# Four orders for the moving columns of an attention kernel's matmuls

**Trace summary.** One profiled execution on the slowest core, in us unless ns is written; L12 is line 12 of the kernel. 1 busy time (PEld: TensorE's weight loads), 2 busy tenths in 40 slices (PEclk: granted clock), 3 DMA queues, 4 the chain that ended last, 5 costly groups with the idle time before them and its releaser, 6 DMA issues.

```text
span 2122.3 us, 29216 instructions
## 1 busy us (share of the span) xinstructions
PE 2116.4 (100%) x9323; PEld 1750.0 (82%) x9323; DVE 1624.2 (77%) x3692; ACT 783.0 (37%) x1408; POOL 621.6 (29%) x400
## 2 busy tenths in 40 slices
PE   9999999999999999999999999999999999999999
PEld 7888888888888888888888888888888888888887
DVE  5777787876878867888777877778877787777855
ACT  5252332524334243342433424234242332523321
POOL 2330424304243141421404224042240423304222
PEclk9999999999999999999999999999999999999999
DMA  5323323233323324133332333323333323233211
GB/s 164 80 80 80 93 77 70 79 94 85 87 52 86 93 81 98 40 99 79 98 80 51 108 59 99 80 59 99 77 82 80 79 80 79 79 80 96 63 40 60
DMA packets 211420, 172.07 MB, mean 81 GB/s; under 512 B 7417, under 2 KB 200193, under 8 KB 203265
## 3 DMA queue, kind: packets, MB, share of 16 engines
q1 hardware_dynamic: 211168, 171.08, 31.7%
q10 hardware_dynamic: 160, 0.14, 0.0%
HBM read 137.63 MB, written 33.55 MB: 81 GB/s over the span
## 4 chain that ended last, share of the span: by engine, by line
PE 100%; DVE 0%; ACT 0%; issue 0%; DVEq 0%; POOL 0%; POOLq 0%
PE work L922 22%; PE work L924 22%; PE work L923 22%; PE o_ps L922 11%; PE o_ps L924 11%; PE o_ps L923 11%; PE o_ps L1055 1%; PE work L965 0%; PE work L1069 0%; DVE res L798 0%; PE work L1062 0%; PE o_ps L1034 0%; DVE v_lo L745 0%; ACT v_hi L454 0%; DVEq L72 0%
## 5 line engine op out<-in xcount | busy, mean ns | idle before, releaser
L834 DVE TENSOR_TENSOR prob<-e_sb,prob 128x512 f32<-128x512 f32 x256 | 223.5, 873 | 270.4 <-ACT e_sb L517 268.5
L922 PE MATMUL work<-hT_hi,uT_hi 128*128 128x512 f32 x1024 | 398.3, 389 | 0.0
L923 PE MATMUL work<-hT_lo,uT_hi 128*128 128x512 f32 x1024 | 398.3, 389 | 0.0
L924 PE MATMUL work<-hT_hi,uT_lo 128*128 128x512 f32 x1024 | 398.3, 389 | 0.0
L922 PE MATMUL o_ps<-v_hi,pT_hi 128*128 128x512 f32 x1024 | 398.3, 389 | 0.0
L923 PE MATMUL o_ps<-v_lo,pT_hi 128*128 128x512 f32 x1024 | 398.3, 389 | 0.0
L924 PE MATMUL o_ps<-v_hi,pT_lo 128*128 128x512 f32 x1024 | 398.3, 389 | 0.0
L374 POOL TENSOR_TENSOR prob_sum<-prob 128x512 f32<-128x512 f32 x32 | 41.6, 1300 | 1042.7 <-DVE prob L834 1042.7
L374 POOL TENSOR_TENSOR prob_sum<-prob_sum,prob 128x512 f32<-128x512 f32 x192 | 263.0, 1370 | 225.2 <-DVE prob L834 225.2
L517 ACT ACTIVATE e_sb<-work,s_col 128x512 f32<-128x512 f32 x256 | 175.7, 686 | 392.6 <-PE work L924 392.1
L767 DVE STREAM_TRANSPOSE prob<-adj_in 128x512 f32<-128x512 f32 x256 | 280.7, 1096 | 0.0
(11 more groups left out here) (102 smaller groups left out, 3017.5 us busy)
## 6 DMA issues: line engine op xcount, KB each, us to landing
adj_in<-in_adj_dram SPq DMA_DIRECT2D x256, 256.0 KB, 4.6
xn<-in_x_dram SPq DMA_DIRECT2D x128, 256.0 KB, 5.5
res<-in_x_dram SPq DMA_DIRECT2D x32, 1024.0 KB, 4.8
out_dram<-res SPq DMA_DIRECT2D x31, 1024.0 KB, 3.9
adj_in<-in_L_gnn_Wk_w_dram SPq DMA_DIRECT2D x4, 256.0 KB, 4.4
adj_in<-in_L_gnn_Wq_w_dram SPq DMA_DIRECT2D x4, 256.0 KB, 4.7
res<-in_L_gnn_Wv_w_dram SPq DMA_DIRECT2D x2, 512.0 KB, 7.4
out_dram<-res SPq DMA_DIRECT2D x3, 256.0 KB, 2.7
```

What stands on the lines that cost most here:

```text
L834: dve.tensor_tensor(prob[:, u % RING], e_sb[:, u % 2], prob[:, u % RING], ALU.mult).then_inc(prob_ready, 1)
L922: pe.matmul(out_ps, lhs_hi, rhs_hi, start=first, stop=False)
L923: pe.matmul(out_ps, lhs_hi, rhs_lo, start=False, stop=False)
L924: return pe.matmul(out_ps, lhs_lo, rhs_hi, start=False, stop=last)
```

**Old kernel.**

| what | value |
|---|---|
| time, median of 2 runs | 2124.97 us (2124.85 to 2125.1) |
| profiled execution, its own time | 2124.05 us |
| its span in the trace | 2122.3 us |
| TensorE matmuls busy | 2116.4 us, 9,323 instructions |
| TensorE weight loads busy | 1750.0 us |
| VectorE busy | 1624.2 us |
| ScalarE busy | 783.0 us |
| GpSimd busy | 621.6 us |
| granted TensorE clock | 1.0 of full speed |

**Task.**

```python
h = jnp.maximum(_layernorm(x, axis=-1), 0.0)
query = jnp.einsum('bnd,od->bno', h, Wq_w) + Wq_b
keyt = jnp.einsum('bnd,od->bno', h, Wk_w) + Wk_b
value = jnp.einsum('bnd,od->bno', h, Wv_w) + Wv_b
weight = jnp.einsum('bqd,bkd->bqk', query, keyt)
weight = adj * jnp.exp(weight)
weight = weight / jnp.sum(weight, axis=2, keepdims=True)
return x + jnp.einsum('bqk,bkd->bqd', weight, value)
```

**Change tried.** In the three matmuls of `product`, the output in PSUM and the moving operand are taken through the same rearranged view, so that each result still lands at its own place. An order is a pair (parts, run): the 512 columns are seen as `parts` blocks, each of several runs of `run` columns; the matmul takes the first run of every block, then the second run of every block, and so on. Values use runs of 16 columns (64 bytes) in 16 blocks, with 128 bytes between starts of runs; `uT` runs of 16 in 8 blocks (256 bytes); scores runs of 8 (32 bytes) in 32 blocks (64 bytes); the weighted sum runs of 32 (128 bytes) in 4 blocks (512 bytes).

```diff
+    V_ORDER, U_ORDER, SCORE_ORDER, SUM_ORDER = (16, 16), (8, 16), (32, 8), (4, 32)
...
-            def product(out_ps, lhs_hi, lhs_lo, rhs_hi, rhs_lo, first, last):
+            def in_runs(cols, parts, run):
+
+                return cols.rearrange("p (a l k) -> p l a k", a=parts, k=run)
+
+            def product(out_ps, lhs_hi, lhs_lo, rhs_hi, rhs_lo, first, last, order):
+
+                out_ps, rhs_hi, rhs_lo = (in_runs(t, *order) for t in (out_ps, rhs_hi, rhs_lo))
 
                 pe.matmul(out_ps, lhs_hi, rhs_hi, start=first, stop=False)
                 pe.matmul(out_ps, lhs_hi, rhs_lo, start=False, stop=False)
...
-                                   hT_hi[:, c, queries], hT_lo[:, c, queries], c == 0, c == CH - 1)
+                                   hT_hi[:, c, queries], hT_lo[:, c, queries], c == 0, c == CH - 1, SCORE_ORDER)
...
-                                   v_hi[:, i], v_lo[:, i], i == 0, i == TILES - 1)
+                                   v_hi[:, i], v_lo[:, i], i == 0, i == TILES - 1, SUM_ORDER)
...
-                                       wvT_hi[:, c], wvT_lo[:, c], c == 0, c == CH - 1)
+                                       wvT_hi[:, c], wvT_lo[:, c], c == 0, c == CH - 1, V_ORDER)
...
-                                       hT_hi[:, c, cols], hT_lo[:, c, cols], c == 0, c == CH - 1)
+                                       hT_hi[:, c, cols], hT_lo[:, c, cols], c == 0, c == CH - 1, U_ORDER)
```

**Estimate beforehand.** The prediction took TensorE to bound the kernel, busy 2,116 of 2,122 us. Hiding all lost cycles would save 123 us and leave about 2,002 us; expecting about two thirds, 82 us, it forecast 2,043 us, range 2,003 to 2,130.

**After the run.** Run time went up by 3.7%.

The changed kernel takes 2202.99 us (2202.91 to 2203.08) against 2124.97 us before, 78.0 us more; the ratio is 1.0368, with a 95% interval of 1.0352 to 1.0385. It became slower.

What follows compares the result with a forecast made beforehand.

Steps and rivals of the forecast that it cites:

- bound by TensorE: Whole kernel: TensorE busy 2,116 of 2,122 us, with 9,216 matmuls about 226.7 ns apart making 2,089 us of the span.
- The step that failed: In all four matmul stages, hops hide lost cycles: 9,216 x 13.3 ns = 123 us, about two thirds expected back, 82 us.
- one cycle per 16 consecutive columns: In each 512-column matmul, the 32 cycles above one a column arise from consecutive addresses, so hops can hide them.
- the fixed cost: In each matmul, the 32 extra cycles belong to the instruction, so nothing moves; within 2% had chance 0.30.
- The strongest other way: In every matmul, each run costs one more cycle: mean 37 cycles, 143 us, 2,268 us; slower by over 2%, chance 0.15.
- VectorE as the next bound: In parts of a graph, VectorE, busy 9.4 to 9.9 of 10 us, becomes the bound before TensorE is 6% faster.
- the two reasons for taking only two thirds: For 82 of 123 us: four orders hardly all do equally well, and VectorE would become the bound in places.

**Why the prediction was wrong.**

The prediction read the kernel as bound by TensorE, with 9,216 matmuls 226.7 ns apart. That was right: the growth of this distance alone, added over the stages, makes 79.1 us, where 78.0 were measured.

**The step that failed** was that hops could hide the 32 cycles by which a matmul of 512 columns exceeds one cycle a column, and that two thirds of their 123 us would come back (2,043 us); what a hop itself costs stood in this sum at nothing. The opening for it was that the loss could be one cycle per 16 consecutive columns. With narrower matmuls in consecutive order, in a kernel that leaves out part of the products, the mean excess was 39, 37 and 28 cycles for 448, 384 and 256 columns, and not the 28, 24 and 16 that such a loss would leave; where the distances settled, 384 and 256 columns had 32 cycles as 512 have. None of the ten orders tried came below the 544 cycles of consecutive reading in the mean of a stage; the best were 1 cycle above it. So none of them won back any of the 32 cycles, and in place of the 82 us expected back, 78.0 us were lost. The prediction did name the fixed cost, but as the way to no change, and its range ended at 2,130 us.

**The main cause of the measured time** is the reading of the moving operand in short runs. With the hops in the reads alone the kernel took 2202.93 us, as the changed kernel does (2202.99); with the hops in the PSUM writes alone it took 2124.44 us against 2124.53 before, ratio 1.0 (0.999 to 1.001). In each stage the reads in runs put 14 to 32 cycles on top of the 544.

**The strongest other way**, one more cycle for each run and 2,268 us, had the right sign and put the loss at the hops, where it was found, but was too large (143 us more, where 78.0 were measured). Values and `uT` with 32 runs lost 31.7 and 30.8 cycles, and the sum with 16 runs lost 16.7, close to one each. The scores, in runs of 8 columns, were mis-sized: 64 cycles were put down, 13.8 were measured. The mean over all matmuls is 20.6 cycles and not 37. One cycle a run is no law either, as the table of all orders tried shows.

Mean cycles above 544, by order, and by the stage in which the order was used:

| blocks, run in columns | runs | bytes of a run, between starts | cycles lost |
|---|---|---|---|
| 64, 4 | 128 | 16, 32 | 16.0 (scores), 15.7 (sum) |
| 32, 8 | 64 | 32, 64 | 13.8 (scores), 14.1 (values) |
| 16, 8 | 64 | 32, 128 | 9.4 (sum) |
| 16, 16 | 32 | 64, 128 | 31.7 (values), 32.8 (scores) |
| 8, 16 | 32 | 64, 256 | 30.8 (`uT`), 28.7 (sum), 28.7 (scores) |
| 2, 16 | 32 | 64, 1,024 | 32.0 (`uT`) |
| 8, 32 | 16 | 128, 256 | 23.8 (values) |
| 4, 32 | 16 | 128, 512 | 16.7 (sum), 16.1 (`uT`) |
| 4, 64 | 8 | 256, 512 | 1.0 (`uT`) |
| 2, 128 | 4 | 512, 1,024 | 1.2 (values) |

The five orders that were used in more than one stage cost nearly the same in each, within about 2 cycles, which rules out the stage, its buffers or the other engines' work at that time as the main reason. The means are no price of a hop, though: the runs of 16 columns in 16 blocks settle into losses of 24 and 40 cycles in turn, and with runs of 64 and of 128 columns the whole loss lies in the first nine distances of a stage (231 to 232 ns in the mean), behind which the distances are the 226.67 ns of consecutive order. So what a matmul loses depends also on where it stands in the sequence. What inside the read path makes runs of 16 columns cost most, those of 4, 8 and 32 less and those of 64 and more almost nothing was not found; a clash of the moving reads with the weight loads that run beside them was not tried, and the weight loads' own mean length, 188 ns before and after, does not decide it.

**VectorE as the next bound**, one of the two reasons for taking only two thirds, was not put to the test by the change, as TensorE did not become faster. The kernel with narrower matmuls in values and `uT`, at 2022.6 us about 102 us shorter, shows such a wait: at the start of the scores TensorE waited for VectorE's low part of `uT`, 14 times and 9.3 us in all. So VectorE does become the bound at that place, for a small part of the gain.

The Trainium skill, page "SBUF — State Buffer", section "Specifications (TRN2)", tells of 16-byte lines, of which each needs two accesses or more for full bandwidth, with a penalty for each crossing to a new one. If tiles begin on a line, all ten orders read whole lines and cross 128 of them in 512 columns, as consecutive reading does, and that rule would leave the time at about 2,125 us; the runs show 1 to 33 cycles more per matmul, so it does not account for the loss here. The page "PSUM — Partial Sum Buffer" of the Trainium skill, section "Specifications (TRN2)", says that any non-contiguous pattern there slows matmuls significantly. With the writes alone in runs of 32 to 128 bytes the trace shows 226.67 ns in every stage and the ratio 1.0 (0.999 to 1.001); for these runs the measurement decides, and they cost nothing.

**What to carry to other kernels.**

Before an excess over one cycle a column is called hideable, find what it scales with: a few matmuls of other widths show whether it belongs to the matmul or to the column, if the distances are read one by one, where they have settled, and not as a mean alone. Where TensorE reads this float32 type back to back, leave the moving operand in consecutive columns, or in runs of 64 columns (256 bytes) and more, if the layout needs hops, which cost about 1 cycle a matmul here; on the PSUM side, runs as short as 8 columns were free in this kernel. And where a change acts on both ends of an instruction, one run for each end settles the cause.

**What the runs showed of the hardware that was not expected.**

- With all matmuls 512 columns wide, distances in consecutive order are 544.0 cycles in all four stages of the kernel before, with VectorE busy for 4.2 to 9.9 of 10 us and the DMA moving 25 to 203 GB/s beside them.
- The loss from reading in runs does not grow with the number of runs: 128 runs of 16 bytes cost 16 cycles, 32 runs of 64 bytes about 32, and 8 runs of 256 bytes 1, all of it at the start of a stage.
- Where widths change within a stage, the distances become irregular: in `uT`, 384-column matmuls came 168 to 185 ns apart before they settled at 173.3, and full-width ones between them, in consecutive order, up to 236 ns apart in place of 226.7.
- In one order and one stage the loss of single matmuls can alternate: 24 and 40 cycles in the values with runs of 16 columns in 16 blocks.
